# A mixture-of-experts decoder layer: the experts' rows added into the output by indirect transfers with addition, instead of stored by slot, gathered and summed by sequence

## The chip, the cores and the metric

The kernel runs on one core of a Trainium2 chip. The metric is the device time of one execution in microseconds (us). A profiled execution gives, beside its time, the span from the first to the last instruction; all rows below are from one such execution of the kernel before. PE is TensorE, ACT is ScalarE, DVE is VectorE, POOL is GpSimd and SP is SyncE, which here only issues transfers.

## What is computed

x has 32 sequences of 128 tokens with 256 features. Three blocks follow one another, each added to x: a gated self-attention, a cross-attention, and a layer of 8 experts of which each token uses 2. Only the third one is changed:

```
x = x + _L0_xattn_ref(_layernorm(x), ctx, ctx, ...)        # block 2
router_logits = einsum('bsd,de->bse', layernorm(x), gate_w)
top_logits, top_idx = top_k(router_logits, 2)
top_w = softmax(top_logits)                                # the two shares of a token
h = silu(einsum('bsd,edf->ebsf', layernorm(x), w1))
y = einsum('ebsf,efd->ebsd', h, w2)
x = x + sum over the two experts of top_w * y
```

## The kernel before

The kernel has three stages, self-attention, cross-attention and experts; each is a block of instruction lists, one per engine, written in program order, and each engine starts a stage when all have left the one before. x stays in SBUF (`x_sb`) throughout. Products are made in three passes of split numbers: a weight or activation is split into a high part (made by ACT) and a low part (the difference, made by DVE or POOL).

The **cross-attention** runs over 16 pairs of sequences, one turn for a pair, as a pipeline in which a turn also holds the end of the pair before it. At the end of a pair, `add_out` (L1500) adds the projection to `x_sb`, and the router follows: statistics, the normed rows, a transpose (`rT`), the logits (`rL`). After the last pair a turn of kind "tail" does this alone.

Tokens are **sorted by expert** in two segments: 20 sequences and 12. The sort gives each (token, expert) pair a slot in a padded list of tiles of 128 rows, in which every tile has one expert: 47 tiles and 31, 78 in all. `Dispatch.lay_out` (ACT, L384 and L385) writes a sequence's normed rows and its slots into a buffer, and `Dispatch.scatter` (POOL, L392) sends them by two indirect transfers to `xs_dram`, once for each of the two experts. The first segment is sent during the last turns of the cross-attention, the second one during the first expert turns.

The **expert stage** is one loop over tiles, `tiles.turns`, with four jobs for PE in a turn j: `h` of tile j (L1794 to L1796), the transpose `hT` of tile j-1 (L1802), the transpose `xT` of tile j+2 (L1810), and `y` of tile j-2 (L1822 to L1824). SP loads a tile's rows four turns ahead (`xg`, L1759). ACT evicts all four jobs (L1849, L1855, L1859, and L1866 for `y_out`), DVE makes the low parts (L1940, L1945). In the first turns the two weight tensors are split, expert by expert: w1 by ACT (L1832) and DVE (L1885), w2 by ACT (L1836) and POOL (L1970).

The **results** take three steps. SP stores each `y_out` by slot to `ys_dram` (L1762). When all tiles of a segment are stored, POOL gathers the two rows of each token of a sequence by two indirect transfers (`yg`, L1988). DVE adds them to `x_sb` with the token's two shares (`combine`, L1927 and L1930), and SP stores the sequence to `out` (L1738). For the first segment this happens beside the tiles of the second; for the second segment nothing is left beside it.

Of the kernel before, what the change touches and what calls it, by code (L numbers as in the profile page):

```python
# [23 lines left out]
RING = 4  # L24
CLEAR_TURNS = 26
# [149 lines left out]
class Shared:  # L175


    def __init__(self, nc, ctx, B):
        def sb(name, shape, dt=F32):
            return ctx.enter_context(nc.sbuf_tensor(name, shape, dt))  # L180

        self.B = B
# [6 lines left out]
                                                          "tiles_done")]  # L189
# [17 lines left out]
        self.tile_w = sb("tile_w", [1, sum(self.tiles)], mybir.dt.int32)  # L207


class Sorting:  # L210


    def __init__(self, nc, sh, ctx, s):
# [25 lines left out]
        self.const_step, self.const_done, self.step_done, self.hot_done, self.slots_done, self.tiles_done = sh.sort_sems  # L239
# [40 lines left out]
    def choose_one(self, dve, k):  # L280
# [10 lines left out]
        if k == 0:  # L291
# [4 lines left out]
                                ALU.add).then_inc(self.hot_done, 1)  # L296

# [68 lines left out]
class Dispatch:  # L366


    def __init__(self, nc, sh, ctx, name, buffers):
        self.nc, self.sh, self.buffers = nc, sh, buffers  # L370
        self.send = [ctx.enter_context(nc.sbuf_tensor(f"{name}_send{i}", [P, D], F32)) for i in range(buffers)]
        self.send_at = [ctx.enter_context(nc.sbuf_tensor(f"{name}_send_at{i}", [P, 2, 1], mybir.dt.int32)) for i in range(buffers)]

        self.send_in, self.scatter_ready = sh.sem(f"{name}_send_in"), sh.sem(f"{name}_scatter_ready")
        self.sent = [sh.sem(f"{name}_sent{i}") for i in range(2 * buffers)]

    def lay_out(self, act, b, u, sends):


        nc, sh, col = self.nc, self.sh, bass.ds(b, 1)  # L380
# [3 lines left out]
        nc.scalar.activation(self.send[u][:], sh.x_sb[:, b, :], ACT.Identity, bias=sh.e_shift[:, col], scale=sh.e_rstd[:, col])  # L384
        nc.scalar.copy(self.send_at[u][:], sh.slot[:, :, col]).then_inc(self.send_in, 1)  # L385

    def scatter(self, pool, n, u, dst):
# [3 lines left out]
        for k in range(2):  # L391
            pool.indirect_dma_start(out=dst, out_offset=bass.IndirectOffsetOnAxis(ap=self.send_at[u][:, k, 0:1], axis=0),  # L392
                                    in_=self.send[u][:], in_offset=None).then_inc(self.sent[2 * u + k], 16)

    def finish(self, pool, sequences):
        for sent in self.sent:
            pool.wait_ge(sent, 16 * (sequences // self.buffers))


def self_attention(nc, sh, x, w_attn, w_proj, ln_w2, rope_cos, rope_sin, cross_weights, cross_raw_in, cross_late_in,  # L400
# [8 lines left out]
    with ExitStack() as ctx:  # L409
# [22 lines left out]
        zero_row = sb("zero_row", [P, D])  # L432
# [81 lines left out]
        def zeros(n):  # L514
            return zero_row[:].rearrange("p (o d) -> p o d", o=1).to_broadcast([P, n, D])
# [469 lines left out]
        def _(pool):  # L985
# [36 lines left out]
            pool.wait_ge(const_step, 7)  # L1022
# [6 lines left out]
            pool.wait_ge(const_step, 9)  # L1029
# [37 lines left out]
def cross_attention(nc, sh, jobs_before, ctx_x, gate_w, raw_in, late_in, w1, w1_in, xs_dram, xs_cleared):  # L1067
# [19 lines left out]
    with ExitStack() as ctx:  # L1087
        def sb(name, shape, dt=F32):
# [3 lines left out]
        w_hi = [sb(f"cw_hi{n}", [P, 2048], F32R) for n in range(4)]  # L1092
        w_lo = [sb(f"cw_lo{n}", [P, 2048], F32R) for n in range(4)]
        c_sb = sb("c_sb", [P, 2, D])
# [4 lines left out]
        xn = sb("c_xn", [P, 2, D])  # L1099
        gate_sb = sb("gate_sb", [P, KD, E])  # L1100
        sort = Sorting(nc, sh, ctx, 0)
        dispatch = Dispatch(nc, sh, ctx, "b", 2)
# [19 lines left out]
        w_hi_done, w_done, c_in, gate_in = sem("cw_hi_done"), sem("cw_done"), sem("c_in"), sem("gate_in")  # L1122
# [9 lines left out]
        oT_hi_done, oT_done, x_added, x_seen = (sem(f"c_{n}") for n in ("oT_hi_done", "oT_done", "x_added", "x_seen"))  # L1132
# [13 lines left out]
            "tail": list(last_turn),  # L1146
# [26 lines left out]
        def _(sync):  # L1173
# [3 lines left out]

            sync.dma_start(gate_sb[:], gate_w.rearrange("(k p) n -> p k n", p=P)).then_inc(gate_in, 16)
            for it in turns(sync, PAIRS, 2, 0, LATE):
                if it.nxt:  # L1180
# [6 lines left out]
                    load(it)  # L1187
                if it.kind == "first":

                    sync.wait_ge(w_done, 4)  # L1190
                    sync.dma_start(sh.raw[:, :].rearrange("p (e k n) -> p e k n", e=w1.shape[0], k=KD),
                                   w1.rearrange("e (k p) n -> p e k n", p=P)).then_inc(w1_in, 16)

        @block.tensor
        def _(pe):
# [89 lines left out]
            for it in turns(pe, PAIRS, 2, 0, LATE):  # L1285
# [39 lines left out]
                if it.prev:  # L1325
# [11 lines left out]
                if it.prev:  # L1337
# [720 lines left out]
```

## Time and profile before

| | us |
|---|---|
| median of 3 runs | 1733.05 (1732.81 to 1733.63) |
| the profiled execution | 1731.91 |
| its span | 1730.2 |
| cross-attention's last add to x, start (DVE L1500) | 1371.56 |
| first `y_out` of the expert stage (ACT L1866) | 1401.32 |
| last `y_out` (ACT L1866) | 1688.78 |

The times inside the profile count from the start of the span. The profiled execution lies 1.71 us above its span, and the median 1.14 us above the profiled execution.

### The profile page before, as it was taken

How to read it: one execution, taken by the hardware profiler on the slowest of the kernel's cores; microseconds unless marked ns; L12 is line 12 of the kernel's file. 1: busy time of each engine (PE TensorE's matmuls, PEld its weight loads, DVE VectorE, ACT ScalarE, POOL GpSimd, SP SyncE). 2: the span in 40 equal slices, each digit the busy share in tenths (PEclk: the TensorE clock that was granted, in tenths of full speed). 3: DMA queues.
4: the chain of work that ended last, by engine and by line, in shares of the span. 5: the costliest groups of instructions: out<-in, count | busy, mean ns of one | idle time of the engine just before them, and what ended most of it. 6: DMA issues, size and time to landing. Idle time of an engine off the chain costs nothing. (4 is left out here: it accounts for less than half of the span.)

```text
span 1730.2 us, 39427 instructions
## 1 busy us (share of the span) xinstructions
PE 1582.6 (91%) x12564; PEld 1395.1 (81%) x12565; DVE 1126.4 (65%) x2423; ACT 906.1 (52%) x2183; POOL 798.0 (46%) x711
## 2 busy tenths in 40 slices
PE   6899999999999998699999999999899679999990
PEld 4688888888888887589898998988888558888880
DVE  5777777776777776387777777778776573223532
ACT  3566666666666666354444444444454366544440
POOL 3677777777777776322222222222255444002505
PEclk8899999999999999799999999999999889999995
DMA  6111111111111111120000000000011133223523
GB/s 195 52 47 53 54 43 43 43 43 43 43 43 43 43 43 64 37 105 8 7 6 6 12 6 6 6 6 8 7 53 47 56 125 125 88 73 116 179 90 115
DMA packets 69600, 94.27 MB, mean 54 GB/s; under 512 B 8224, under 2 KB 57504, under 8 KB 69536
## 3 DMA queue, kind: packets, MB, share of 16 engines
q1 hardware_dynamic: 62688, 76.58, 14.2%
q0 software_dynamic: 6144, 16.79, 3.1%
q8 instruction: 38, 0.62, 0.1%
q14 instruction: 26, 0.21, 0.0%
q10 hardware_dynamic: 704, 0.07, 0.0%
HBM read 59.59 MB, written 33.82 MB: 54 GB/s over the span
## 5 line engine op out<-in xcount | busy, mean ns | idle before, releaser
L1618 POOL TENSOR_TENSOR p<-p,rden 128x512 f32<-128x512 f32 x128 | 131.4, 1048 | 376.7 <-DVE rden L1477 376.7
L1940 DVE TENSOR_TENSOR hT_lo<-ring,hT_hi 128x512 fp32r<-128x512 f32 x78 | 53.9, 691 | 161.8 <-ACT hT_hi L1855 161.7
L704 ACT ACTIVATE aT<-ring 128x512 f32<-128x512 f32 x128 | 75.9, 619 | 145.0 <-PE ring L594 145.0
L1988 POOL DMA_INDIRECT yg<-ys_dram,take_at x64 | 62.6, 978 | 182.7 <-SPq L1744 106.4
L572 PE MATMUL ring<-wa_lo,xT_hi 128*128 128x512 f32 (+1 forms) x320 | 131.6, 411 | 6.1 <-DVE xT_lo L923 6.1
L994 POOL TENSOR_TENSOR t<-t 128x512 f32<-128x512 f32 x96 | 124.4, 1309 | 27.1 <-DVE t L829 27.0
L604 PE MATMUL ring<-v,aT 128*128 128x65 f32 x1024 | 133.8, 274 | 2.3 <-ACT aT L704 1.1
L604 PEld LDWEIGHTS ring<-v,aT 128*128 128x128 f32 x1024 | 127.4, 193 | 9.6 <-issue 2.3
L1000 POOL TENSOR_TENSOR f_sb<-var_y,pow_half 128x8 f32<-128x8 f32 x64 | 115.3, 1801 | 22.1 <-DVE var_y L859 22.1
L1371 ACT COPY pT<-ring 128x512 f32<-128x512 f32 x128 | 69.5, 591 | 101.0 <-PE ring L1263 100.9
L573 PE MATMUL ring<-wa_hi,xT_lo 128*128 128x512 f32 (+1 forms) x320 | 120.8, 377 | 0.0
L574 PE MATMUL ring<-wa_hi,xT_hi 128*128 128x512 f32 (+1 forms) x320 | 120.7, 377 | 0.0
L1361 ACT ACTIVATE p<-p 128x512 f32<-128x512 f32 x128 | 81.3, 636 | 56.1 <-DVE p L1466 55.3
L1461 DVE TENSOR_REDUCE smax<-score 128x4 f32<-128x512 f32 x128 | 87.1, 681 | 18.0 <-PE score L1253 18.0
L1822 PE MATMUL ring<-w_lo,hT_hi 128*128 x312 | 94.8, 304 | 3.4 <-issue 3.4
L1466 DVE TENSOR_TENSOR p<-score,smax 128x512 f32<-128x512 f32 x128 | 88.5, 691 | 7.5
L989 POOL TENSOR_TENSOR raw<-raw,rinv 128x512 f32<-128x512 f32 x64 | 74.7, 1176 | 35.0 <-DVE rinv L846 35.0
L572 PE MATMUL ring<-wp_lo,yT_hi 128*128 128x256 f32 x256 | 76.7, 299 | 13.6 <-DVE yT_lo L852 13.6
L989 POOL TENSOR_TENSOR r<-r,rinv 128x512 f32<-128x512 f32 x64 | 75.1, 1184 | 29.7 <-DVE rinv L846 29.7
L1849 ACT ACTIVATE h<-ring 128x512 f32<-128x512 f32 x78 | 46.7, 598 | 79.7 <-PE ring L1796 79.5
L1824 PE MATMUL ring<-w_hi,hT_hi 128*128 x312 | 88.1, 282 | 0.0
L1823 PE MATMUL ring<-w_hi,hT_lo 128*128 x312 | 88.0, 282 | 0.0
(226 smaller groups left out, 5326.8 us busy)
## 6 DMA issues: line engine op xcount, KB each, us to landing
gate_all<-gate_dram SPq DMA_DIRECT2D x32, 512.0 KB, 4.2
xg<-xs_dram SPq DMA_DIRECT2D x78, 128.0 KB
ys_dram<-y_out SPq DMA_DIRECT2D x78, 128.0 KB
xs_dram<-zero_row SPq DMA_DIRECT2D x26, 256.0 KB, 3.7
c_sb<-in_ctx SPq DMA_DIRECT2D x16, 256.0 KB, 2.7
raw<-in_w SPq DMA_DIRECT2D x1, 4096.0 KB, 15.0
raw<-in_w SPq DMA_DIRECT2D x8, 512.0 KB, 7.7
out<-yg SPq DMA_DIRECT2D x32, 128.0 KB, 1.7
```

What stands on the lines that cost most here:

```text
L572: nc.tensor.matmul(out, a_hi[:, k, :], w_lo[:, k, cols], start=(k == 0), stop=False)
L573: nc.tensor.matmul(out, a_lo[:, k, :], w_hi[:, k, cols], start=False, stop=False)
L574: last = nc.tensor.matmul(out, a_hi[:, k, :], w_hi[:, k, cols], start=False, stop=(k == K - 1))
L604: last = nc.tensor.matmul(bank[:, k * 65:(k + 1) * 65], aT[g % 2][:, k, :], v_sb[(it.rep - 1) % 2][:, 4 * half + k, :], start=True, stop=True)
L989: nc.gpsimd.tensor_tensor(r, r, rinv[it.rep % 2][:, 4 * g:4 * g + 4].rearrange("p (h o) -> p h o", o=1).to_broadcast([P, 4, P]), ALU.mult) ...
L994: nc.gpsimd.tensor_tensor(t1[j][:], t1[j][:], t2[j][:], ALU.add).then_inc(rope_added, 1)
L1000: nc.gpsimd.tensor_tensor(f_sb[:, cols], var_y[:, cols], pow_half[:, 0:8], ALU.pow).then_inc(f_done, 1)
L1466: nc.vector.tensor_tensor(p_sb[i][:], score_bank[i][:], smax[:, i, :].rearrange("p (h o) -> p h o", o=1).to_broadcast([P, 4, P]), ALU.subt ...
L1618: nc.gpsimd.tensor_tensor(p_sb[i][:], p_sb[i][:], rden[:, i, :].rearrange("p (h o) -> p h o", o=1).to_broadcast([P, 4, P]), ALU.mult).then ...
L1822: nc.tensor.matmul(bank[:, 0:D], hT_hi[u][:, k, :], lo, start=(k == 0), stop=False)
L1823: nc.tensor.matmul(bank[:, 0:D], hT_lo[u][:, k, :], hi, start=False, stop=False)
L1824: last = nc.tensor.matmul(bank[:, 0:D], hT_hi[u][:, k, :], hi, start=False, stop=(k == KF - 1))
```

## The change

Three things happen together.

**The results.** A row that is sent to `xs_dram` now carries two more numbers: its token's index and its share (258 columns, `W`, in place of 256). An empty row of a tile has an index outside of the output. ACT's eviction of `y` multiplies by the share; then POOL sends the tile, row by row, to the output's row of that index with an indirect transfer that adds (L2084). Since two tiles can hold the same token, each of these transfers waits for all before it (`add_done`). `ys_dram`, the gathers, `combine` and the stores by sequence are gone. The output must hold x before the first addition: SP stores each pair of sequences from `x_sb` during the cross-attention (`store_x`).

**The weights.** SBUF is laid out anew so that more of the expert weights can be there early: w2 of six experts is loaded in the last cross-attention turn, and the high part of w1 of four experts is made there too, by ACT, the low part by DVE. The first four tiles are loaded before the stage ends.

**The router of the last pair** moves from the cross-attention's tail into the first expert turns (`last_stats`, `last_rows`, the jobs `lT` and `lL`).

The core of the diff:

```diff
@@ class Dispatch, lay_out
-        nc.scalar.activation(self.send[u][:], sh.x_sb[:, b, :], ACT.Identity, bias=sh.e_shift[:, col], scale=sh.e_rstd[:, col])
+        nc.scalar.activation(send[:, :, 0:D], sh.x_sb[:, b, :].rearrange("p (o d) -> p o d", o=1).to_broadcast([P, 2, D]),
+                             ACT.Identity, bias=sh.e_shift[:, col], scale=sh.e_rstd[:, col])
+        nc.scalar.copy(send[:, :, D:D + 1].bitcast(I32),
+                       sh.token[:, col].rearrange("p (o d) -> p o d", o=1).to_broadcast([P, 2, 1]))
+        nc.scalar.copy(send[:, :, D + 1:D + 2], sh.share[:, :, col])
         nc.scalar.copy(self.send_at[u][:], sh.slot[:, :, col]).then_inc(self.send_in, 1)
...
@@ cross_attention, sync
+            def store_x(it):
+                sync.wait_ge(x_added, 2 * it.b)
+                sync.sem_inc(x_stored_seen, 1)
+                sync.dma_start(out.rearrange("(n two) t d -> n t two d", two=2)[it.b - 1],
+                               x_sb[:, bass.ds(2 * it.b - 2, 2), :]).then_inc(sh.out_x, 16)
...
+                if it.kind == "last":
+                    jobs.wait_filled(sync, it, "k3")
+                    for e in range(4):
+                        sh.load_w2(sync, w2, e)
...
+                if it.kind == "tail":
...
+                    sync.wait_ge(xs_sent, 1)
+                    for j in range(XG):
+                        sync.dma_start(sh.in4[:, j, :], xs_dram[0][j * P:(j + 1) * P, :]).then_inc(sh.xg_in[j], 16)
...
@@ cross_attention, scalar
                 send(it, 3)
+                if it.kind == "last":
+                    act.wait_ge(w1_in, 16)
+                    jobs.wait_filled(act, it, "k3")
+                    for e in range(EARLY):
+                        sh.split_w1_hi(act, e)
...
@@ experts, sync
-                if j >= 2:
-                    sync.wait_ge(y_done, it.at(1, -1))
-                    sync.dma_start(rows(ys_dram, it, -2), y_sb[j % 2][:]).then_inc(y_stored[j % 2], 16)
...
-            store_all(NT)
-            with sync.Fori(S0 // CS, B // CS) as m:
-                for u in range(CS):
-                    store_out(m, u)
...
+            sync.wait_ge(sh.out_x, 16 * (B // 2))
+            sync.wait_ge(add_done, 16 * NT)
...
@@ experts, scalar
-                    nc.scalar.copy(y_sb[u][:], bank[:, 0:D]).then_inc(y_done, 1)
+                        act.wait_ge(add_done, it.at(16, -48))
+                    j = bass.ds(it.at(1, -2), 1)
+                    nc.scalar.activation(y_sb[u][:], bank[:, 0:D], ACT.Copy, scale=share_all[:, j]).then_inc(y_done, 1)
...
@@ experts, gpsimd
-            with pool.Fori(S0 // CS, B // CS) as m:
-                gather(m, True, ys_dram[1])
+            pool.wait_ge(sh.out_x, 16 * (B // 2))
+            for it in tiles.turns(pool, (LOOP_AT, scatter_to, 4), (scatter_to + 1, tile_loop_end, 4)):
+                if 0 <= it.rep + 1 < E and it.m is None:
+                    split_w2_low(it.rep + 1)
+                if it.m is not None and it.rep <= scatter_to and it.rep % 2 == 0:
+                    k = (it.rep - LOOP_AT) // 2
+                    dispatch.scatter(pool, it.m * 2 + (k + 1), k, xs_dram[1])
...
+                if it.has("y"):
+                    pool.wait_ge(idx_done, it.at(1, -1))
+                    pool.sem_inc(add_ready, 1)
+                    pool.wait_ge(y_done, it.at(1, -1))
+                    pool.sem_inc(add_ready, 1)
+                    if it.rep >= 3:
+                        pool.wait_ge(add_done, it.at(16, -32))
+                        pool.sem_inc(add_ready, 1)
+                    pool.indirect_dma_start(out=out_rows, out_offset=bass.IndirectOffsetOnAxis(ap=idx_at[(it.rep - 2) % 4][:, 0:1], axis=0),
+                                            in_=y_sb[it.rep % 2][:], in_offset=None, bounds_check=B * P - 1, oob_is_err=False,
+                                            compute_op=ALU.add).then_inc(add_done, 16)
```

The token's indices and shares come out of the loaded tile by three small DVE copies a turn (`idx_all`, `share_all`, `idx_at`).

POOL, at the end of the program: in the kernel before, the loop that gathers the second segment, after all tiles are stored (`yg` is the buffer, `take_at` the slots; a row whose last word is x2 stands for two transfers).

```order
L1996 UNCONDITIONAL_BRANCH
L1996 ISA
L1984 ISA
L1988 DMA yg<-ys_dram,take_at 128x256 x2
L1984 REGISTER_ALU
L1988 DMA yg<-ys_dram,take_at 128x256 x2
```

In the changed kernel, POOL's loop over two turns of tiles in which the second segment is still sent (`c_send` is what is sent, `out` the output, `y_out` a tile's result).

```order
L450 DMA xs_dram<-c_send,c_send_at 3968x258 x2
L2077 ISA
L2082 ISA
L2084 DMA out<-y_out,idx_at 4096x256
L2077 REGISTER_ALU
L2082 REGISTER_ALU
L2084 DMA out<-y_out,idx_at 4096x256
```

The transfers to the output have moved from a loop behind the tiles into the turns of the tiles, one to a turn, and stand in one queue with the two scatters of every second turn.

ACT, from the last sends of the cross-attention to its end, before:

```order
L384 ACTIVATE b_send<-x_sb,e_shift,e_rstd 128x256
L385 COPY b_send_at<-slot 128x2
L1371 COPY pT<-ring 128x512 x2
L1382 CAST oT_hi<-ring 128x512
L1442 COPY r_xnT<-ring 128x512
L1087 UNCONDITIONAL_BRANCH
L1829 UNCONDITIONAL_BRANCH
L1832 CAST w_hi<-raw 128x1024 x2
```

And in the changed kernel (`w_second` holds the high part of w1, `pT` the transposed probabilities of the last quarter):

```order
L438 ACTIVATE raw<-x_sb,e_shift,e_rstd 128x2x256
L440 COPY raw<-token 128x2
L442 COPY raw<-share 128x2
L443 COPY b_send_at<-slot 128x2
L233 CAST w_second<-raw 128x1024 x4
L1459 COPY pT<-ring 128x512 x2
L1470 CAST oT_hi<-ring 128x512
L1147 UNCONDITIONAL_BRANCH
L1919 UNCONDITIONAL_BRANCH
```

Four splits of w1 have moved ahead of the last `pT`, the router's `r_xnT` has left this place, and a send has two copies more.

## Rows read from the trace of the kernel before

**Rows 1.** The page: TensorE's busy share and granted clock, in tenths, in 40 slices.

```profile
PE   6899999999999998699999999999899679999990
...
PEclk8899999999999999799999999999999889999995
```

**Rows 2.** Busy time by stretch: length, PE, PEld, DVE, ACT, POOL, clock, DMA share, GB/s.

```profile
1330.00:1379.00 49.00, 33.99 (x276) 30.04 (x272) 25.12 (x57) 16.71 (x36) 23.48 (x25) 0.87 0.11 38
1379.00:1466.30 87.30, 69.38 (x411) 58.62 (x412) 48.78 (x100) 54.39 (x108) 37.76 (x32) 0.92 0.40 129
1466.30:1592.90 126.60, 125.26 (x840) 111.28 (x838) 37.69 (x77) 62.69 (x146) 13.70 (x15) 1.00 0.28 85
1592.90:1678.40 85.50, 83.23 (x553) 73.65 (x554) 40.95 (x101) 40.01 (x93) 31.83 (x33) 1.00 0.50 153
...
1689.20:1730.20 41.00, 0.00 (x0) 0.00 (x0) 12.71 (x36) 0.00 (x0) 23.76 (x24) 0.52 0.39 119
```

**Rows 3.** Timeline of ACT, evictions of y: tiles 0, 13, 15, 50, 73, 75 and 77.

```profile
1401.32 0.37 ACT L1866 COPY y_out<-ring 128x256 f32<-128x256 f32 x1 [2.33 <-PE ring L1824]
...
1458.17 0.37 ACT L1866 COPY y_out<-ring 128x256 f32<-128x256 f32 x1 [0.71 <-PE ring L1824]
...
1466.30 0.37 ACT L1866 COPY y_out<-ring 128x256 f32<-128x256 f32 x1 [0.74 <-PE ring L1824]
...
1592.93 0.37 ACT L1866 COPY y_out<-ring 128x256 f32<-128x256 f32 x1 [0.68 <-PE ring L1824]
...
1678.37 0.37 ACT L1866 COPY y_out<-ring 128x256 f32<-128x256 f32 x1 [0.74 <-PE ring L1824]
...
1684.89 0.37 ACT L1866 COPY y_out<-ring 128x256 f32<-128x256 f32 x1 [0.79 <-PE ring L1824]
...
1688.78 0.37 ACT L1866 COPY y_out<-ring 128x256 f32<-128x256 f32 x1 [1.53 <-PE ring L1824]
```

**Rows 4.** Timeline of POOL and DVE: the last gather, and the sum that waits for it.

```profile
1721.76 0.95 POOL L1988 DMA_INDIRECT yg<-ys_dram,take_at  x1 [0.30 <-issue]
...
1724.77 0.48 DVE L1927 SCALAR_TENSOR_TENSOR yg<-yg,share,x_sb 128x256 f32<-128x256 f32 x1 [1.34 <-DMA yg<-ys_dram,take_at]
```

**Rows 5.** DMA issues: count, KB of each, median us from issue to landing.

```profile
c_sb<-in_ctx SPq DMA_DIRECT2D x16, 256.0 KB, 2.7
...
out<-yg SPq DMA_DIRECT2D x32, 128.0 KB, 1.7
...
yg<-ys_dram,take_at POOLq DMA_INDIRECT x64, 3.0
...
xs_dram<-b_send,b_send_at POOLq DMA_INDIRECT x40, 2.4
```

**Rows 6.** Timeline of DVE, ACT and PE, end of cross-attention to first expert turn.

```profile
1371.56 0.42 DVE L1500 TENSOR_TENSOR x_sb<-x_sb,ring 128x256 f32<-128x256 f32 x1 [2.40 <-PE ring L1201]
...
1361.33 0.59 ACT L1371 COPY pT<-ring 128x512 f32<-128x512 f32 x1
...
1378.90 1.99 ACT L1832 CAST w_hi<-raw 128x1024 fp32r<-128x1024 f32 x2 [2.45 <-PEq L1087]
...
1384.97 1.04 ACT L1836 CAST w_hi<-raw 128x1024 fp32r<-128x1024 f32 x1 [1.78 <-DMA raw<-in_w]
...
1388.27 0.60 ACT L1849 ACTIVATE h<-ring 128x512 f32<-128x512 f32 x1
...
1380.87 1.27 PE L1810 MATMUL ring<-ident,xg 128*128 128x128 f32 x4 [2.49 <-DMA xg<-xs_dram]
...
1376.60 1.79 PE L1342 MATMUL ring<-gate_sb,r_xnT 128*128 128x8 f32 x8 [0.77 <-ACT r_xnT L1442]
```

**Rows 7.** Groups by line: count, busy us, mean ns, idle before by releaser.

```profile
L384 ACT ACTIVATE b_send<-x_sb,e_shift,e_rstd 128x256 f32<-128x256 f32 x20 | 11.9, 596 | 9.2 <-DMA xs_dram<-b_send,b_send_at 9.1
...
L385 ACT COPY b_send_at<-slot 128x2 int32<-128x2 int32 x20 | 3.5, 177 | 0.0
...
L1933 DVE COPY take_at<-slot 128x2 int32 x32 | 5.3, 165 | 0.0
```

More of the change, by code:

```diff
@@ L1438, in _ @@
                     take_out(it, 1)
-                if it.prev:
+                    send(it, 2)
+                if it.prev and it.kind != "tail":
                     bank = filled(act, it, "rT")
@@ L1553, in _ @@
                     sums(it, 0)
+                if it.kind == "tail":
+                    for e in range(2):
+                        sh.split_w1_lo(dve, e)
                 if it.prev:
@@ L1577, in _ @@
                     take_out(it, 0)
+                if it.kind == "tail":
+                    for e in range(2, EARLY):
+                        sh.split_w1_lo(dve, e)
                 if it.prev:
                     add_out(it, 1)
+                if it.prev and it.kind != "tail":
                     router_stats(it)
                 if late(it, SORT_AT + 1):
+                    sort.shares(dve)
                     sort.place(dve)
@@ L1654, in experts @@
     NT = T0 + T1
-    XG = 4
     assert EW == KF * D
-    ys_dram = [nc.dram_tensor(f"ys_dram{s}", (n * P, D), F32).ap() for s, n in enumerate(sh.tiles)]
     with ExitStack() as ctx:
@@ L1796, in _ @@
                         last = nc.tensor.matmul(bank[:, :], gT_hi[u][:, k, :], hi, start=False, stop=(k == KD - 1))
+                    last.then_inc(ring_filled, 1)
+                if it.has("lT"):
+                    bank = it.start(pe, "lT")
+                    pe.wait_ge(l_xn_done, 1)
+                    for u_ in range(2):
+                        for k in range(KD):
+                            last = nc.tensor.transpose(bank[:, u_ * D + k * P:u_ * D + (k + 1) * P], l_xn[:, u_, k * P:(k + 1) * P],
+                                                       ident[:])
+                    last.then_inc(ring_filled, 1)
+                if it.has("lL"):
+                    bank = it.start(pe, "lL")
+                    pe.wait_ge(l_xnT_done, 1)
+                    for u_ in range(2):
+                        for k in range(KD):
+                            last = nc.tensor.matmul(bank[:, u_ * E:(u_ + 1) * E], l_xnT[:, u_, k * P:(k + 1) * P], sh.gate_sb[:, k, :],
+                                                    start=(k == 0), stop=(k == KD - 1))
                     last.then_inc(ring_filled, 1)
@@ L1849, in _ @@
                     nc.scalar.activation(h_sb[u][:], bank[:, :], ACT.Silu).then_inc(silu_done, 1)
+                if it.has("lT"):
+                    bank = it.filled(act, "lT")
+                    nc.scalar.copy(l_xnT[:].rearrange("p u d -> p (u d)"), bank[:, :]).then_inc(l_xnT_done, 1)
                 if it.has("hT"):
@@ L1874, in _ @@
+                if it.rep == COUNT_AT + 1:
+                    sort.exponential(act)
                 if it.rep == LOOP_AT - 1:
+                    act.wait_ge(sort.share_done, sort.done)
                     act.wait_ge(sort.slots_done, sort.done)
-                    for u in range(CS):
-                        dispatch.lay_out(act, S0 + u, u, None)
-                if it.m is not None and it.rep <= send_to:
-                    dispatch.lay_out(act, it.m * CS + (S0 + CS + it.rep % CS), it.rep % CS, it.m * 16 + 16)
+                    for k in range(2):
+                        dispatch.lay_out(act, S0 + k, k, None)
@@ new lines, in last_rows @@
+            def last_rows():
+                dve.wait_ge(l_rstd_done, 1)
+                for u in range(2):
+                    last = nc.vector.tensor_scalar(l_xn[:, u, :], x_sb[:, B - 2 + u, :], l_bn2[:, u, 0:1],
+                                                   sh.e_rstd[:, B - 2 + u:B - 1 + u], ALU.subtract, ALU.mult)
+                last.then_inc(l_xn_done, 1)
+                one = lambda t: t.rearrange("p (u o) -> p u o", o=1)
+                nc.vector.scalar_tensor_tensor(out=one(sh.e_shift[:, B - 2:B]), in0=l_bn2[:, :, 0:1], scalar=-1.0,
+                                               in1=one(sh.e_rstd[:, B - 2:B]), op0=ALU.mult, op1=ALU.mult).then_inc(l_xn_done, 1)
```

375 lines of the change are left out of this document (196 added, 179 removed).

## The prediction

> **What bounds the kernel now.** I read the slices first [rows 1]: TensorE is busy nine tenths or more nearly to the end, with a dip at slices 31 to 33, where the cross-attention ends and the experts begin, and the last slice without PE. The change touches just these places, so the windows come next [rows 2]. From 1466.3 to 1592.9 PE is busy 125.26 of 126.6 us at the full clock: the expert turns are PE's. From 1689.2 to 1730.2, 41 us, PE and ACT do nothing; POOL works 23.76 us and DVE 12.71. From 1330 to 1379 PE is busy 33.99 of 49 us with a granted clock of 0.87.
>
> The evictions of `y` give the turn [rows 3]. Tiles 15 to 50 take 1592.93 - 1466.30 = 126.63 us for 35 turns: 3.62 us. Tiles 50 to 73, beside which the first segment is gathered and summed, take 85.44 for 23: 3.71. Tiles 0 to 13 take 56.85 for 13: 4.37, since the weights are still being split and the second segment sorted. The last `y` starts at 1688.78, and then come 41.4 us of stores, gathers, sums and stores to the span's end. In them POOL is the chain: an indirect transfer takes 0.95 us of POOL and 0.30 of issue [rows 4], and 24 of them make 30.
>
> **What is removed.** All of the 41.4 us behind the last tile, and the 23 turns' 3.71 - 3.62, 2.1 us in all. In place of the 41.4 stands the end of a chain of additions, so I need the time of one.
>
> **What one addition costs.** The trace has none of these. An indirect transfer of the same 128 rows of 1 KB lands 2.4 us after its issue as a scatter (reads SBUF, writes HBM), and 3.0 as a gather (reads HBM, writes SBUF) [rows 5]. The gather that ends the kernel shows how a waiting engine sees it: issued at 1721.76, used at 1724.77 [rows 4]. An addition reads both and writes HBM. It can't be shorter than the scatter: lower end 2.4. One after the other, with one issue of 0.95, they are 3.0 + 2.4 - 0.95 = 4.45: upper end. I take 3.4: it is nearest to the gather, since the read from HBM must come before the write, and I add 0.4 for the write to HBM and the second stream.
>
> Every addition waits for the one before, and the wait's release adds some 0.15 (the median gather and the used one differ by hundredths, and POOL's ordinary gap is 0.30). So the chain's period is about 3.55, between 2.55 and 4.75, against PE's turn of 3.62. **The whole forecast hangs on this comparison.** Under 3.62 the additions are covered by PE's turn. Above it, the two `y_out` buffers fill in a few turns, ACT waits in front of its eviction of `y`, behind which the next `h` waits, PE with it, and the chain sets the turn. Of 78 tiles the first 14 have longer turns anyhow; so each 0.1 us above 3.62 costs 64 x 0.1 = 6.4 us.
>
> The Trainium skill has two rules on this. "DMA: Bandwidth & Descriptors", in Rules for kernel authors, says that an accumulating transfer reads its destination and writes it later with nothing to hold the bytes in between, so that one must wait for the semaphore of the one before; no run here shows what happens without. The chain therefore can't be pipelined. Its section Anatomy of one DMA gives 2.0 us and the bytes over 436 GB/s for a transfer that POOL issues, an estimated 2.3 us here; this trace's gather has 3.0 for it, and that is used. By the page's figure the additions would be covered with ease, and the sum some 3 us lower, from the end alone.
>
> **The other costs of the tile turns.** *POOL*: in 24 turns, two scatters stand in front of every second addition. From one addition's issue on, 0.95 + 3 x 0.30 + 2 x 0.95 = 3.75 us pass until POOL can issue the next, a little above 3.55: 3.75 + 3.55 = 7.30 for a pair of turns of 7.23, 12 x 0.07, 1 us. A send's buffer comes free later, and ACT may wait for it in front of the next eviction: up to 1.5 us a pair, 18 in all, if nothing covers it; PE needs that `h` only after the next tile's matmuls, so I take 2 more, 3 in sum. *DVE*: three copies of one column, 0.16 each [rows 7], 0.5 us a turn; DVE is busy 37.69 of 126.6 [rows 2], so the wait for PE hides them (39 us if it didn't). *ACT*: `y` with a column of scales costs between the 0.37 of the copy [rows 3] and the 0.60 of a send [rows 7]; ACT is busy half the time, so nothing. *SP* loses its stores by slot and loads four turns ahead: nothing.
>
> **The end.** The last tiles come faster than additions can: tile 77's `y` is 3.89 us behind tile 75's [rows 3]. Three additions of 3.55 from 1685.4 on end at 1696.0, and SP's wait ends the kernel some 0.4 later: 7.6 us behind the start of the last `y` in place of 41.4. Gain 33.8.
>
> **The seam between the stages.** From the last add's end, 1371.98, to ACT's first instruction of the experts, 1378.90 [rows 6], stands the router of the last pair; without it and with 0.4 for the change of stage, 6.5 us less. Against it, ACT now has four splits in front of `pT`, of 1.04 each [rows 6]: `pT`, at 1361.33 before, starts 4.2 later, and AV, the projection and the last add with it. The two longer copies of a send are offset by the third buffer: before, sends waited 9.1 us for theirs [rows 7]. The first tiles are there already: PE waited until 1380.87 for them, 2.0 less. The first `h` was evicted at 1388.27, behind ACT's wait for w2 until 1384.97 and two more splits: some 3 less. The moved router costs PE 1.79 and a transpose of 0.6 in the first turns: 2.4 more. Fewer splits in the first 13 turns, more small copies: 2 less. Sum: -6.5 + 4.2 - 2.0 - 3.0 + 2.4 - 2.0 = -6.9. The ends: -15 if the first turns fall to 3.9, and +8 if the splits delay `pT` without the gains behind it.
>
> **The cross-attention before that.** Sixteen stores of 256 KB wait on SP for adds that are done when SP comes to them; a transfer of this size lands in 2.7 us [rows 5], and nothing waits for it but POOL's first split of w2. The 0.16-us copies of 20 sends lie in turns where ACT is less than half busy (16.71 of 49 us from 1330 on [rows 2]). Zero, and 5 us if not.
>
> **The sum** against the span of 1730.2: end -33.8, gathers beside the tiles -2.1, seam -6.9, sends +3.0: 1690.4. The profiled execution lies 1.7 above its span and the median 1.1 above that: **1693 us**, own range 1684 to 1702.
>
> **The rivals.**
> *The chain of additions sets the turn, but stays cheaper than what is saved* (period 3.7 to 4.2). For it: the forecast's 3.55 is only 0.07 under the turn, and a second read may lengthen the data's part. At 4.15 it costs 64 x 0.53 = 34: 1727. That second read has a price here: 256 KB loaded land in 2.7, 128 KB stored in 1.7 [rows 5]; if 128 KB more cost 1.0, an addition is 3.0 + 1.0, and its period 4.15. The Trainium skill states the like in "Collectives: The Full Stack", Part 3 (Why ReduceScatter is half of AllGather): the add itself costs nothing, but it needs two source reads for one write. No run here shows that yet.
> *The additions cost more than all that is saved.* The gains are 39.8, so this begins at a period of 3.62 + 39.8 / 64 = 4.24, an addition of 4.1. At the upper end, 4.75, it gives 1690.4 + 72 = 1763 and, with the 2.8, 1765. For it: read and write really stand one behind the other in each row, and POOL checks each index against a bound. Against: gather and scatter differ by only 0.6.
> *The seam gives nothing*: splits in front of `pT` cost 8 net, additions covered: 1708.
> That a tile's rows land elsewhere, or padding is added too, would not change the time.
>
> **Chances.** Forecast 0.49, chain up to 4.2 0.25, seam 0.05: faster, 0.79. A period of about 4.2 to 4.3 lands within 0.2% (3.5 us, what the measurement tells from no change): 0.04. Slower: 0.17. The range, 1684 to 1733, leaves out the slower rival and 0.03 for a seam better than I think.
>
> **What would show it.** The additions' landing time, and POOL's wait in front of L2084: on `y_out` if covered, on the addition before if not. In that case ACT's eviction of `y` waits for a transfer, the spacing of `y` equals the addition's period, and PE's busy share falls below nine tenths in the last slices. The first `y` near 1393 and 8 us between the last `y` and the end show the seam and the end right. Wrong it is if an addition takes 4 us or more.

## The result, and the profile after

The changed kernel takes 1767.48 us (median of 4 runs, 1766.47 to 1769.3) against 1732.93 (1732.57 to 1733.63) on the same chip: a ratio of 1.0209, 95% interval 1.0195 to 1.0223. It is slower by 34.6 us, where 1693 was predicted; the rival that gave 1765 is what came. The profiled execution took 1769.3, its span 1767.6.

The evictions of `y` answer to [rows 3]: timeline of ACT in the changed kernel, tiles 0, 13, 35, 50 and 77.

```profile
1390.34 0.47 ACT L1952 ACTIVATE y_out<-ring,share_all 128x256 f32<-128x256 f32 x1 [2.13 <-PE ring L1914]
...
1462.86 0.49 ACT L1952 ACTIVATE y_out<-ring,share_all 128x256 f32<-128x256 f32 x1
...
1566.52 0.47 ACT L1952 ACTIVATE y_out<-ring,share_all 128x256 f32<-128x256 f32 x1 [2.26 <-DMA out<-y_out,idx_at]
...
1633.59 0.47 ACT L1952 ACTIVATE y_out<-ring,share_all 128x256 f32<-128x256 f32 x1 [2.98 <-DMA out<-y_out,idx_at]
...
1755.17 0.47 ACT L1952 ACTIVATE y_out<-ring,share_all 128x256 f32<-128x256 f32 x1 [3.08 <-DMA out<-y_out,idx_at]
```

What ended the idle time in front of them has changed: it was PE, now it is the landing of an addition. From tile 50 to 77 one eviction follows another after 121.58 / 27 = 4.50 us. The same rows of every kernel give the table on which the rest of this text stands (us; the sends of segment 1 lie in the stretch 13 to 35; "end" is from the last eviction's start to the span's end):

| | before | after | e1 | e2 | e3 | e7 | e9 | e8 |
|---|---|---|---|---|---|---|---|---|
| start of tile 0's `y` | 1401.3 | 1390.3 | 1385.9 | 1390.0 | 1388.3 | 1388.8 | 1388.7 | 1390.0 |
| tiles 0 to 13 | 56.9 | 72.5 | 62.4 | 65.3 | 66.5 | 67.2 | 61.1 | 61.7 |
| tiles 13 to 35 | 80.6 | 103.7 | 89.8 | 96.8 | 100.0 | 101.8 | 80.9 | 82.0 |
| tiles 35 to 77 | 150.0 | 188.7 | 148.7 | 149.5 | 149.3 | 187.8 | 149.3 | 149.6 |
| end | 41.4 | 12.4 | 3.0 | 13.3 | 9.5 | 12.4 | 9.5 | 20.7 |

So before the first `y` 11.0 us are gained and behind the last one 29.0, and the tile turns lose 15.7 + 23.1 + 38.6 = 77.4. The slices show the same: for [rows 1], TensorE no longer stays at nine tenths in the last third.

```profile
PE   6899999999999998799999999998998677788885
...
PEclk8899999999999998799999999999998899999998
```

The chain that ended last, changed kernel (start, length, what):

```profile
1702.77 3.79 DMA out<-y_out,idx_at
...
1706.66 0.03 POOLq L2084
1706.69 0.49 issue
...
1707.30 0.11 issue
1707.41 3.77 DMA out<-y_out,idx_at
```

It is made of additions alone: 3.79 us from an addition's start to the signal of its landing, then 0.85 on POOL's own queue until the next starts, of which one stretch of 0.49 follows the step at L2084, the addition's own line; what fills it the trace doesn't name. Together 4.64. This text calls the first part the landing and the second the release. Groups of instructions, the page's queue line and the row of DMA issues (median us to landing) answer to [rows 5]:

```profile
L2084 POOL DMA_INDIRECT out<-y_out,idx_at x78 | 122.2, 1567 | 195.3 <-ACT y_out L1952 104.5
L1952 ACT ACTIVATE y_out<-ring,share_all 128x256 f32<-128x256 f32 x78 | 37.2, 476 | 142.5 <-DMA out<-y_out,idx_at 120.8
```

```profile
q0 software_dynamic: 14304, 16.87, 5.6%
...
out<-y_out,idx_at POOLq DMA_INDIRECT x78, 3.8
```

An addition takes GpSimd 1.57 us, where the last gather took 0.95 [rows 4], and lands after 3.8, where scatter and gather took 2.4 and 3.0. The additions' share of the queue's packets is 14304 - 3072 (the 64 scatters, as the run without additions shows), 144 for each.

The seam, for [rows 6]: timeline of DVE and ACT.

```profile
1371.84 0.42 DVE L1597 TENSOR_TENSOR x_sb<-x_sb,ring 128x256 f32<-128x256 f32 x1
```

```profile
1361.71 1.06 ACT L1459 COPY pT<-ring 128x512 f32<-128x512 f32 x2
...
1376.60 0.60 ACT L1932 ACTIVATE h<-ring 128x512 f32<-128x512 f32 x1
```

The last add comes 0.3 later than before, and the first `h` is evicted 11.7 earlier.

The theory that the experiments test: the serial chain of additions, 4.6 us from start to start, sets the tile's turn. Against it stand: other parts of the change made the turns longer; GpSimd's or the queue's throughput; the result buffers; the sends.

### The profile page after: what moved, and what is told of

Read it like the earlier page. It is cut to its first block and busy times, and to the rows that moved or that the text cites. A ratio compares the mean times of both kernels' runs of the same rounds, so it can differ in the third digit from the quotient of the medians.

```text
span 1767.6 us, 40193 instructions
## 1 busy us (share of the span) xinstructions
PE 1597.0 (90%) x12564; PEld 1403.8 (79%) x12565; DVE 1106.6 (63%) x2560; ACT 920.2 (52%) x2248; POOL 857.1 (48%) x727
## 3 DMA queue, kind: packets, MB, share of 16 engines
q0 software_dynamic: 14304, 16.87, 5.6%
## 5 line engine op out<-in xcount | busy, mean ns | idle before, releaser
L2084 POOL DMA_INDIRECT out<-y_out,idx_at x78 | 122.2, 1567 | 195.3 <-ACT y_out L1952 104.5
L1868 PE MATMUL ring<-w_lo,gT_hi 128*128 x156 | 69.1, 443 | 60.8 <-ACT h L1932 22.8
L1952 ACT ACTIVATE y_out<-ring,share_all 128x256 f32<-128x256 f32 x78 | 37.2, 476 | 142.5 <-DMA out<-y_out,idx_at 120.8
L1912 PE MATMUL ring<-w_first,hT_hi 128*128 x312 | 96.4, 309 | 5.5 <-DVE hT_lo L2026 3.1
L1868 PEld LDWEIGHTS ring<-w_lo,gT_hi 128*128 128x128 f32 x156 | 29.7, 190 | 77.3 <-issue 73.7
```

What stands on the lines that cost most here:

```text
L1868: nc.tensor.matmul(bank[:, :], gT_hi[u][:, k, :], lo, start=(k == 0), stop=False)
L1912: nc.tensor.matmul(bank[:, 0:D], hT_hi[u][:, k, :], lo, start=(k == 0), stop=False)
L2084: pool.indirect_dma_start(out=out_rows, out_offset=bass.IndirectOffsetOnAxis(ap=idx_at[(it.rep - 2) % 4][:, 0:1], axis=0), in_=y_sb[it.rep ...
```

## The experiments

### Without additions, and stores in their place

e1 takes the additions away, e2 keeps everything and only stores.

```diff
-                    pool.indirect_dma_start(out=out_rows, ..., compute_op=ALU.add).then_inc(add_done, 16)
+                    pool.sem_inc(add_done, 16)                                       # e1
+                    pool.indirect_dma_start(out=out_rows, ...).then_inc(add_done, 16)  # e2
```

> Every indirect addition of the experts' stage is replaced by a plain increment of its semaphore on GpSimd, so the experts' results are left out of the output and nothing else changes. Theory (the additions' serial chain, 4.6 us from one to the next, sets the turn of a tile): with no chain the 77 turns from the first y eviction to the last go back to about 287 us, their length in the kernel before, the first y eviction stays at 1390, and the end is 5 to 8 us: 1680 to 1690 us. Rival 1 (the moved router, the splits or the two extra columns made the turns longer, not the additions): above 1740 us. Rival 2 (the sends of segment 1 are slow by themselves, +23 us in that stretch): about 1705, with the loss between tiles 13 and 35.

> The same indirect transfer at the same places with the same waits, but it stores its rows in place of adding them (sums are left out of the output). Theory, chain of 4.6 us made of 1.54 us on GpSimd, about 2.4 until the landing and 0.75 until the next start: if the addition itself is what is dear, the row nearest is the scatter of 0.95 us on GpSimd and 2.4 to 2.8 to landing, the period falls to about 3.5 and the time to 1685 to 1700; if the bounds check or the skipped rows make GpSimd's 1.54 us, only the read of the old row falls away, the period is about 4.0 and the time about 1720. Rival (a chain's length is not what sets the turn, but the number of GpSimd's instructions and their waits): no change, 1760 to 1770.

e1: 1692.26 us, ratio to before 0.977 (0.9747 to 0.9793). Tiles 35 to 77 take 148.7, 1.3 less than before; the loss there is the additions' alone. Their evictions in e1, timeline of ACT (tiles 35 and 77), wait for PE again:

```profile
1538.10 0.47 ACT L1952 ACTIVATE y_out<-ring,share_all 128x256 f32<-128x256 f32 x1 [0.89 <-PE ring L1914]
...
1686.79 0.47 ACT L1952 ACTIVATE y_out<-ring,share_all 128x256 f32<-128x256 f32 x1 [1.32 <-PE ring L1914]
```

Tiles 13 to 35 keep 9.2 us of loss and tiles 0 to 13 keep 5.6 that aren't theirs. The time came 2 us above the theory's range for that.

e2: 1712.56 us, 0.988 (0.986 to 0.9899), above the expected 1700, but with 149.5 for tiles 35 to 77: stores one after the other are covered. Its end and its stretch of sends make 17 of the 25 us by which its span exceeds e1's. Groups, queue line and DMA issues of e2, and the end of its chain:

```profile
L2084 POOL DMA_INDIRECT out<-y_out,idx_at x78 | 77.1, 989 | 184.3 <-issue 160.8
...
q0 software_dynamic: 6816, 16.86, 2.8%
...
out<-y_out,idx_at POOLq DMA_INDIRECT x78, 2.4
```

```profile
1699.48 2.08 DMA out<-y_out,idx_at
...
1701.70 0.52 issue
...
1702.43 2.10 DMA out<-y_out,idx_at
```

With the same bounds check and waits, a store takes GpSimd 0.99 us, 48 packets, and 2.4 until it has landed (median). The chain shown is that of the last tiles, which are cheaper (e5 below shows why): there a store lands after 2.08 and the next starts 0.87 later, a period of 2.95. Additions of these same tiles land after 2.70, as the end of the changed kernel's chain shows:

```profile
1752.39 2.70 DMA out<-y_out,idx_at
```

So the threefold packets and 1.4 us of a full tile's landing (3.8 against 2.4), 0.58 more of GpSimd's time among them, are the accumulation's, while the 0.85 of release is also the store's. A full store's period is then an estimated 2.4 + 0.87 = 3.3 us, which PE's turn of 3.5 covers (148.7 for 42 turns in e1).

### The price of one addition: its bytes and its rows

e12 adds half of the columns; e5 lets the rows without a token add zeros somewhere harmless instead of being skipped.

```diff
-        out_rows = out.rearrange("b t d -> (b t) d")
+        out_rows = out.rearrange("b t (h d) -> (b t h) d", h=2)                      # e12
-                                            in_=y_sb[it.rep % 2][:], in_offset=None, ...
+                                            in_=y_sb[it.rep % 2][:, 0:D // 2], in_offset=None, ...  # e12
```

```diff
-            nc.gpsimd.iota(zero_row[:, D:D + 1].bitcast(I32), [[0, 1]], base=B * P, channel_multiplier=0)...
+            for z, base in zip(zero_row, ((B - 1) * P, 0)):                          # e5, a row of zeros per segment
+                nc.gpsimd.iota(z[:, D:D + 1].bitcast(I32), [[0, 1]], base=base, channel_multiplier=1)...
-                                            in_offset=None, bounds_check=B * P - 1, oob_is_err=False,
+                                            in_offset=None,                          # e5
```

> Each addition carries half the columns, 512 bytes a row in place of 1,024, to as many rows (the other half of the results is left out, and the half rows stand at other places of the output). Theory (an addition's price goes by its rows, each of which is a packet of its own: 144 a full tile against 48 for a store): GpSimd's 1.57 us stay, landings stay at 3.6 to 3.8 us after the start, period 4.4 to 4.6, 1752 to 1767. Rival (it goes by bytes, read and written): landings of about 2.9 to 3.1, period 3.7, 1695 to 1715.

> No bounds check: the rows of a tile that hold no token add zeros to rows of the other segment instead of being skipped, so that every addition carries 128 rows. Theory (accumulating makes GpSimd's 1.57 us, as the store with the same check took 0.99): GpSimd's time stays, partly filled tiles cost what full ones cost, 1766 to 1774. Rival (the check with its skipped rows is a part of the price together with the accumulation): GpSimd's time falls towards 1.0, the period to 4.1, 1725 to 1745.

e12: 1748.07 us, 1.0085 (1.0068 to 1.0102); between the two, and below the range for "by rows". Its chain:

```profile
1673.16 3.19 DMA out<-y_out,idx_at
1676.48 0.51 issue
1677.21 3.31 DMA out<-y_out,idx_at
```

Half the bytes shorten the landing from 3.78 to 3.2 or 3.3, by some 0.5, at unchanged 1.57 of GpSimd and as many packets (14304 again). If the other half costs as much, about 1.0 of an addition's 3.8 goes with its bytes and 2.8 don't.

e5: 1771.13 us, 1.0224 (1.0207 to 1.0241): GpSimd's time stays at 1567 ns, so the bounds check isn't in the price. The check even saves time. At the end of the first segment (tiles 45 and 46) the additions of the changed kernel start closer together than those of e5 (timeline of POOL; first the changed kernel, then e5):

```profile
1617.13 1.54 POOL L2084 DMA_INDIRECT out<-y_out,idx_at  x1 [2.01 <-DMA out<-y_out,idx_at]
1620.68 1.54 POOL L2084 DMA_INDIRECT out<-y_out,idx_at  x1 [2.00 <-ACT y_out L1952]
```

```profile
1613.04 1.54 POOL L2086 DMA_INDIRECT out<-y_out,idx_at  x1 [2.92 <-DMA out<-y_out,idx_at]
1617.57 1.54 POOL L2086 DMA_INDIRECT out<-y_out,idx_at  x1 [2.98 <-ACT y_out L1954]
```

3.55 against 4.53: where rows are skipped an addition is about 1.0 cheaper, the same 1.0 that e12 gives for the bytes. The last tiles of the second segment show it too: the changed kernel's last four additions start 3.5 us apart, those of e5 4.5 to 4.7.

### Two chains in place of one, and the sends

e3 sends the additions of odd tiles to a second array `acc`, with a semaphore of its own; the additions stay as dear and as many. e7 only lays out the send buffers one turn later; e9 does both.

```diff
-                    if it.rep >= 3:
-                        pool.wait_ge(add_done, it.at(16, -32))
+                    if it.rep >= 4:                                                  # e3, e9
+                        added(pool, it, it.rep - 4)   # the addition two tiles before
-                    pool.indirect_dma_start(out=out_rows, ...).then_inc(add_done, 16)
+                    pool.indirect_dma_start(out=out_rows[it.rep % 2], ...).then_inc(add_done[it.rep % 2], 16)
...
-                if it.m is not None and it.rep <= send_to and it.rep % 2 == 0:
+                if it.m is not None and it.rep <= send_to and it.rep % 2 == 1:      # e7, e9
                     k = (it.rep - LOOP_AT) // 2
                     dispatch.lay_out(act, it.m * 2 + (S0 + 2 + k), k, it.m * 16 + 16)
```

> Additions of even tiles go to the output, those of odd tiles to a second array in DRAM that is cleared in the first stage, each with its own semaphore, so that an addition waits for the one two tiles before it and not for the last one (the second array is not added to the output). Each addition costs what it did. Theory (the wait from one addition to the next sets the turn): two chains side by side, each with 4.6 to 5.5 us for two turns of 3.62, hide: the turns go back to about 3.62 and the time to 1685 to 1700. Rival (throughput: 1.54 us on GpSimd, a packet for each row on the queue): the same 78 additions, no change, 1755 to 1770.

> ScalarE lays out a send buffer of segment 1 one turn later (in odd turns in place of even ones), so that the two scatters which have to land before it were issued a turn earlier; the additions stay serial. Theory (between tiles 13 and 35 too the chain of additions sets the turn, 22 turns of 4.5 to 4.7 us): the 103.7 us of that stretch fall by 4 us at the most: 1763 to 1768. Rival (there ScalarE's wait for the send buffers, 35.9 us in all in the changed kernel, sets the pair of turns, and the chain hides behind it): the stretch falls to 85 to 92 us, 1748 to 1756.

> Two arrays for the additions, as in e3_two_acc (the second one is not added to the output), and the later laying out of e7_late_layout. In e3_two_acc the stretch from tile 13 to tile 35 kept 99.95 us against 89.75 without additions and 80.6 in the kernel before. Theory (with the chain cut, what is left there is ScalarE's wait for send buffers, 24.6 us between 1470 and 1560): the stretch falls to 80 to 88 us, the time to 1697 to 1706. Rival (GpSimd's two scatters and two additions a pair, or TensorE's clock): the stretch stays at 97 to 100, 1714 to 1718.

e3: 1717.11 us, 0.9911 (0.9892 to 0.9931). Tiles 35 to 77 fall to 149.3 with the same 78 additions of 1.57 us: throughput isn't the limit, the wait for the last addition is. But tiles 13 to 35 stay at 100.0, and so the time is above what was expected.

e7: 1758.12 us, 1.0148 (1.013 to 1.0166). Tiles 13 to 35 fall by 1.9 only, as the theory had it; that the time fell 5 us below its range is owed to tiles 0 to 13, 5.3 less: the first of ACT's waits for a send buffer, 6.17 us in the changed kernel, lies there, and is 0.86 here.

e9: 1691.14 us, 0.9768 (0.9749 to 0.9787): below the range. Tiles 13 to 35 take 80.9, as in the kernel before. PE's busy time, from 1470 to 1520 (first row of each pair) and 1580 to 1650 (length, then PE), in windows of the changed kernel, e7, e3 and e9:

```profile
1470.00:1520.00 50.00, 39.90 (x243) 34.78 (x242) 12.03 (x50) 22.82 (x60) 25.67 (x21) 0.93 0.40 77
1580.00:1650.00 70.00, 58.62 (x379) 50.44 (x378) 18.40 (x76) 28.11 (x64) 24.67 (x16) 1.00 0.32 52
```

```profile
1470.00:1520.00 50.00, 40.26 (x263) 34.84 (x262) 14.03 (x60) 24.68 (x64) 28.47 (x23) 1.00 0.41 81
1580.00:1650.00 70.00, 59.12 (x383) 51.16 (x382) 19.27 (x80) 28.26 (x64) 24.67 (x16) 1.00 0.30 52
```

```profile
1470.00:1520.00 50.00, 38.45 (x254) 33.42 (x253) 12.04 (x50) 22.63 (x60) 26.83 (x22) 1.00 0.39 81
1580.00:1650.00 70.00, 68.31 (x460) 61.06 (x459) 23.43 (x100) 35.17 (x77) 29.30 (x19) 1.00 0.38 63
```

```profile
1470.00:1520.00 50.00, 48.90 (x333) 43.95 (x332) 16.86 (x70) 31.21 (x80) 34.70 (x28) 1.00 0.54 104
1580.00:1650.00 70.00, 68.42 (x463) 61.14 (x462) 22.90 (x96) 35.15 (x78) 29.92 (x20) 1.00 0.43 69
```

In the second window one cut suffices. In the first neither does: two limits of nearly the same length stood side by side, and each hid the other. The waits in the stretch 1470 to 1550 name them (engine, line, waited for: us, times, longest); first e7, whose chain is whole, then e3, whose layout is early:

```profile
ACT y_out L1952 <- DMA out<-y_out,idx_at: 25.4, 15, 2.9
ACT c_send L438 <- DMA xs_dram<-c_send,c_send_at: 11.9, 7, 1.9
```

```profile
ACT c_send L438 <- DMA xs_dram<-c_send,c_send_at: 24.6, 7, 3.7
PE ring L1877 <- ACT h L1941: 11.9, 7, 1.8
```

In e3 ACT stands in front of `c_send` until the scatter issued in that very turn has landed, and PE waits for the `h` queued behind it; in e9 the same wait is 1.0 us in 3 times.

### Four result buffers, and a load that meets an addition

The profile puts 104.5 us of GpSimd's idle time down to ACT's `y_out`. e4 gives ACT four buffers, e10 and e11 also hold the loads on SP back.

```diff
-        y_sb = [sb(f"y_out{i}", [P, D]) for i in range(2)]
+        y_sb = [sb(f"y_out{i}", [P, D]) for i in range(4)]                           # e4, e10, e11
-                    if it.rep >= 4:
-                        act.wait_ge(add_done, it.at(16, -48))
+                    if it.rep >= 6:
+                        act.wait_ge(add_done, it.at(16, -80))
...
                     sync.sem_inc(rows_seen, 1)
+                    if j >= LOOP_AT:
+                        sync.wait_ge(add_done, it.at(16, -112))                      # e10; e11: it.at(16, -96)
+                        sync.sem_inc(rows_seen, 1)
```

> Four buffers for the scaled results in place of two, so that ScalarE's eviction waits for the addition four tiles back; the additions stay serial. Theory (the chain of additions): no change, 1763 to 1771. Rival (ScalarE's wait for a free buffer is a link of the chain, since most of GpSimd's idle time before an addition ends with ScalarE's eviction, 104.5 us in 36 gaps): the 0.75 us between a landing and the next start falls away, period 3.9, about 1720 to 1730.

> The four result buffers of e4_four_y, with each tile's load on SyncE held until the addition that it met there has landed. In e4_four_y the loads were issued 1.05 to 1.33 us after an addition's start, and those additions landed 4.2 us after their start on average; in the changed kernel the loads came 2.0 to 2.9 us after, and additions landed after 3.9. Theory (a load just ahead of an addition's packets lengthens its landing, and so the chain, by 0.3 us a turn): landings go back to 3.85, the period to 4.6, the time to 1760 to 1770. Rival (e4_four_y lost by something else, such as VectorE's wait for an index buffer): 1776 to 1782.

> Again four result buffers with the loads held back. In e10_four_y_load the loads still went out 1.2 us after an addition's start, since they had come later than the landing that they were to wait for; now each waits for the landing of the addition in whose shadow it fell. Theory (a load 1.0 to 1.4 us after an addition's start lengthens its landing from about 3.85 to 4.2 or 4.5): loads go out at the landing, before the next addition's packets, landings return to 3.85, the period to 4.6, the time to 1762 to 1770. Rival (four buffers cost the time in another way): landings stay above 4.1 without a load near, or the time stays at 1776 to 1782.

e4: 1778.4 us, 1.0257 (1.0236 to 1.0278). Not the rival's gain; ACT's buffers aren't a link of the chain. But it is 11 us slower than the changed kernel, which no theory had. The timeline of e4, POOL, SP and ACT:

```profile
1701.63 1.54 POOL L2084 DMA_INDIRECT out<-y_out,idx_at  x1 [3.13 <-ACT y_out L1952]
1702.72 0.33 SPq L1844 DMA_DIRECT2D in<-xs_dram  x1
1706.19 0.47 ACT L1952 ACTIVATE y_out<-ring,share_all 128x256 f32<-128x256 f32 x1 [2.06 <-DMA out<-y_out,idx_at]
```

The addition lands 4.56 us after its start (the eviction that it releases starts there). PE now runs further ahead, so the load of a coming tile goes out 1.09 us after an addition's start. From 1640 on this holds for 17 additions in a row, with landings, counted in this way, of 3.66 to 4.56, 4.19 on average; the next 7, with no load near, land after 3.76 to 3.93.

e10: 1779.02 us, 1.0278 (1.0257 to 1.0298). It decides nothing: the landing that the load was to wait for had come already, and loads still went out 1.2 us after a start. e11 waits for the next one: 1767.98 us, 1.02 (1.0182 to 1.0217). Its timeline:

```profile
1700.15 1.54 POOL L2087 DMA_INDIRECT out<-y_out,idx_at  x1 [3.03 <-ACT y_out L1955]
1704.09 0.47 ACT L1955 ACTIVATE y_out<-ring,share_all 128x256 f32<-128x256 f32 x1 [1.57 <-DMA out<-y_out,idx_at]
1704.22 0.33 SPq L1847 DMA_DIRECT2D in<-xs_dram  x1
```

The load goes out behind the landing, which is back at 3.94, and the time at that of the changed kernel. So e4's loss is the meeting of load and addition. One addition of e11, at 1732.31, lands after 5.28 with no load near it; why isn't known.

### A version that beats both

e8 is e9 with the whole sum: `acc` is added to the output by direct transfers, one sequence of segment 0 a turn beside the tiles of segment 1, and the 12 sequences of segment 1 at the end.

```diff
+                if it.m is not None and FOLD_AT <= it.rep < FOLD_AT + S0:
+                    rows = bass.ts(it.m * 4 + (it.rep - FOLD_AT), P)
+                    pool.dma_start(out_rows[0][rows, :], sh.acc[rows, :], accum_op=ALU.add, ...).then_inc(fold_done, 16)
...
+            pool.dma_start(out_rows[0][S0 * P:, :], sh.acc[S0 * P:, :], accum_op=ALU.add, ...).then_inc(fold_done, 16)
```

> The whole computation again: two arrays with two chains, the later laying out, and the second array added to the output by direct accumulating transfers from DRAM to DRAM: one sequence of segment 0 in each of 20 turns from turn 52 on, the 12 sequences of segment 1 in one transfer at the end. The time is that of e9_two_late plus the last transfer and what the 20 do to the turns. Theory: 1700 for e9_two_late, 1.57 MB at the end at 100 to 200 GB/s 8 to 16 us and 2 to wait, little in the turns: 1710 to 1718, faster than both kernels. Rival (an accumulating transfer makes one packet for each small piece and reads its target too, so the last one takes 30 us or more, or the 20 hold up the additions queued behind them on the same queue): 1730 or more.

1704.55 us, 0.9837 (0.9822 to 0.9852) of the kernel before, better than expected because e9 was. DMA issues of e8 from 1600 on:

```profile
out<-acc POOLq DMA_DIRECT2D x17, 128.0 KB, 4.6
...
out<-acc POOLq DMA_DIRECT2D x1, 1536.0 KB, 10.6
```

The 20 transfers beside the turns cost nothing (149.6 against 149.3), the last one its 10.6 us: the end is 20.7 in place of 9.5.

## Why the prediction was wrong

**The price of one addition in the chain** is the step that failed. "I take 3.4 ... the wait's release adds some 0.15": 3.55, just under PE's turn of 3.62. Measured: 3.78 and 0.85, 4.63 together, 1.0 above the turn. Two thirds of the miss, 0.70 of 1.08, are the release. It was read from a gather on which VectorE waited. The chain of the kernel before shows its landing:

```profile
1721.76 2.78 DMA yg<-ys_dram,take_at
```

VectorE starts 0.23 after that (from 1724.54 to 1724.77 [rows 4]). Here GpSimd waits to start a transfer of its own, and from the landing to that start pass 0.85, with a store as with an addition. The remaining 0.38 are in the landing: "nearest to the gather" overlooked that the instruction itself grows, from 0.95 to 1.57 on GpSimd. The bounds of the period, 2.55 and 4.75, hold the 4.63, but not by the text's own terms: 4.45 and 0.15 make 4.60, and only the 0.30 of POOL's ordinary gap makes 4.75. The sign that the prediction set for being wrong, an addition of 4 us or more, looked at the landing alone, and that is 3.78.

**What 0.1 us of period costs.** The prediction's 6.4 for each gives 64 x 1.0 = 64 for the measured 4.63. e9 less the changed kernel gives 11.4 + 22.8 + 39.4 = 73.6 in the turns. From tile 35 on the rule holds (42 x 1.0 = 42 against 39.4); the 22.8 stand for chain and sends together; the 11.4 are in the first tiles, which the rule left out. The mechanism that the prediction gave for this case is what the trace shows: between 1570 and 1750 ACT waits 102.0 us in front of its evictions of `y`, 39 times, for landings. The next `h` stands behind them, and PE then waits 16.5 us, as far as the profile names it, for DVE's low part of the transposed rows (`gT_lo`), which is made from what ACT evicts behind that `h`.

**The slower rival** named this mechanism and 1765; 1767.5 came. That it came so near is partly luck: its 4.75 would lose 47 in the 42 turns from tile 35 on, where 38.6 were lost, and it charged nothing for tiles 0 to 13, where 15.7 were. Of its two reasons the bounds check is out (e2, e5). Of the first, that read and write stand one behind the other, the runs show only that about 1.0 of the landing goes with the bytes. The Trainium skill's "DMA: Bandwidth & Descriptors", Anatomy of one DMA, by which the prediction had estimated 2.3, agrees with the store's 2.4 to landing, not with the addition's 3.8. That page's rule in Rules for kernel authors, by which an accumulating transfer waits for the one before, is kept in e3, e8 and e9 array by array; no run shows what happens without it.

**Sends**: +3.0 predicted, and the reason was right, ACT waiting for a buffer. The prediction saw 1.5 a pair, 18 in all, and took 2, thinking that PE wouldn't need that `h` so soon. With the chain cut, 19.4 of loss stayed (e3), and PE did wait for `h`.

**The seam**: -6.9 predicted, which counts the first 13 turns in; up to the first `y` 11.0 are gained. The term of +4.2 for splits in front of `pT` didn't come: the last add starts 0.3 later. Without the chain, tile 13's `y` starts 8.4 (e9) to 9.8 (e1) earlier than before, and in the changed kernel 4.7 later. **The gathers beside the tiles** gave 0.8 instead of 2.1 (149.3 against 150.0, e9).

**The end**: -33.8 predicted, -29.0 measured, and the additions aren't the reason. The last one has landed by 1762.2, 7.0 after the start of the last `y`, where the prediction had 7.2. But it let the program end 0.4 after that, and the end takes 5.4: a DRAIN on GpSimd's queue, the last step of its program, started at 1759.3 and takes 8.09 us, until 1767.4. The instructions of the program's last line show it (changed kernel: SP, past its wait for the last addition, then GpSimd; below that GpSimd in e1, where no transfer stands before it):

```profile
L1763 SPq COMPARE_BRANCH  x1: 38/38/38, 1762.2 to 1762.2; - x1
L1763 POOLq DRAIN  x1: 8087/8087/8087, 1759.3 to 1759.3; - x1
```

```profile
L1763 POOLq DRAIN  x1: 2021/2021/2021, 1687.6 to 1687.6; - x1
```

All that isn't the chain was thus forecast well in sum: with two chains and the later laying out the kernel takes 1691 us (e9, which leaves the second array unadded), and 1693 was predicted. Term by term, e9's trace has -8.4 up to tile 13, +0.3 in the stretch of the sends, -0.8 from there to the last tile and -31.9 at the end, against the predicted -6.9, +3.0, -2.1 and -33.8. Tiles 0 to 13 stay 4 to 6 us longer than before even without a chain, after a first `y` that comes 13 to 15 earlier; what makes these longer was not followed up.

## What to carry to other kernels

When transfers must wait for one another, price the whole cycle on the engine that issues them: landing, and then the time until that engine starts its next transfer, which a wait seen on another engine doesn't show (0.85 us here on GpSimd, against 0.23 on VectorE). When the result hangs on a comparison as close as 3.55 against 3.62, cut the chain (two arrays, a fold at the end) instead of hoping to fit under the turn. And when undoing one suspect changes a stretch little, undo two together before acquitting either.

## What the runs showed of the hardware

- Accumulation makes an indirect transfer of 128 rows of 1 KB dearer on GpSimd (1.57 us against 0.99), in packets (144 against 48) and to landing (3.8 against 2.4). About 1.0 of the 3.8 goes with the bytes: half the columns save 0.5, and skipped rows save up to 1.0, though their packets remain (14304 in all, in the changed kernel and in e5).
- In these programs, from the landing of one indirect transfer to the start of the next that GpSimd issues after waiting for it pass 0.85 us for additions and 0.87 for stores.
- The DRAIN at the end of GpSimd's program, which starts when the last addition does, takes 8.09 us and ends 5.2 after that addition's landing; in e1, whose last transfer on GpSimd lies far back, it takes 2.02.
- A 129-KB load issued some 1.1 us after an addition's start lengthens its landing, counted to the eviction that it releases, from 3.85 to 4.2 on average; issued 2.0 to 2.9 after the start (changed kernel) or behind the landing (e11), it doesn't. On which path the two meet the trace doesn't tell.
- One accumulating transfer of 1,536 KB from DRAM to DRAM landed in 10.6 us, 12 times the bytes of an indirect addition in less than 3 times its time.
